# Writing the zero-padded q of an mLSTM cell on GpSimd instead of the scalar engine

## The edit

For sequences 2 to 7 GpSimd writes `q_heads` for all 128 partitions, as q times a column that is 1 on the head's 32 partitions and 0 on the others; four instructions of 128x256 for a sequence. The columns (`quad_of`) are made once on VectorE from the identity matrix. The memset of the ring's second half goes. Sequences 0 and 1 stay with ScalarE. All six new calls stand on GpSimd's list behind `rstd_x(1)` and before `finish_cell(0)`.

```diff
+        quad_of = sb("quad_of", [P, HALF], F32)
+        UNPOOLED = 2
@@ tensor: score(i, c)
-                pe.wait_ge(q_ready, i + 1)
+                if i < UNPOOLED:
+                    pe.wait_ge(q_ready, i + 1)
+                else:
+                    pe.wait_ge(q_pooled, i - UNPOOLED + 1)
@@ scalar: spread_heads(i)
                 if i == 0:
-                    act.wait_ge(zeroed, 2)
-                if i >= RING:
-                    act.wait_ge(scores, 2 * (i - RING) + 2)
+                    act.wait_ge(zeroed, 1)
@@ scalar: order of work
             copy_qk(6)
-            spread_heads(2)
             copy_qk(7)
-            spread_heads(3)
             floor_of(0)
-            spread_heads(4)
             decays(0, 0)
...
             decays(2, 1)
-            spread_heads(5)
             decays(3, 0)
-            spread_heads(6)
             decays(3, 1)
             floor_of(1)
-            spread_heads(7)
             decays(4, 0)
@@ gpsimd
-            def clear_heads():
-
-                pool.memset(q_heads[:, RING // 2:], 0.0).then_inc(zeroed, 1)
...
+            def spread_heads(i):
+
+                if i == UNPOOLED:
+                    pool.wait_ge(quads, 1)
+                pool.wait_ge(qk_ready, UNIT.index((False, i // 2)) + 1)
+                if i >= RING:
+                    pool.wait_ge(scores, 2 * (i - RING) + 2)
+                for r in range(HALF):
+                    ins = pool.tensor_scalar(q_heads[:, i % RING, :, r, :], qk[:, i, 0:KC, :], quad_of[:, r:r + 1], 0.0,
+                                             ALU.mult, ALU.add)
+                ins.then_inc(q_pooled, 1)
@@ gpsimd: order of work
             first_constants()
-            clear_heads()
             more_constants()
             gate_weights()
             rstd_x(0)
             copy_vals(0)
             copy_vals(1)
             rstd_x(1)
+            spread_heads(2)
+            spread_heads(3)
+            spread_heads(4)
+            spread_heads(5)
+            spread_heads(6)
+            spread_heads(7)
             finish_cell(0)
@@ vector: make_selectors()
+                dve.tensor_reduce(quad_of[:], ident_f[:].rearrange("p (r d) -> p r d", r=HALF), AX.X,
+                                  ALU.max).then_inc(quads, 1)
```

More of the change, by code:

```diff
@@ L189, in build_program @@
         masks = sem("masks")
+        quads = sem("quads")
         gate_q = sem("gate_q")
@@ L204, in build_program @@
         q_ready = sem("q_ready")
+        q_pooled = sem("q_pooled")
         w_tr = sem("w_tr")
```

## The computation

```python
def _mlstm_cell(q, k, v, ...):            # q = layernorm(x), k = v = ctx; 128 rows x 256
    ...                                   # gates, cumulative sums -> log_D
    D_mat = jnp.exp(log_D - max_log_D)
    qk = jnp.einsum('hsd,htd->hst', qh, kh) / np.sqrt(DH)
    C = qk * D_mat
    normalizer = jnp.maximum(jnp.abs(C.sum(axis=-1, keepdims=True)), jnp.exp(-max_log_D))
    h = jnp.einsum('hst,htd->hsd', C / (normalizer + EPS), vh)
    ...                                   # layer norm of h, times ln_scale
x = x + mlstm(layernorm(x), ctx, ctx)
x = x + ffn(layernorm(x))                 # 1.58-bit style linear, depthwise conv, silu, linear
```

## Baseline

| what | us |
|---|---|
| median of 3 executions | 118.07 |
| lowest of them | 117.5 |
| highest of them | 552.7 |
| span of the profiled execution, its slowest core (core 5) | 117.1 |
| spans of the 8 cores in it | 114.3 to 117.1 |
| TensorE matmul busy | 101.5 (87%) |
| VectorE busy | 90.2 (77%) |
| ScalarE busy | 95.8 (82%) |
| GpSimd busy | 54.1 (46%) |
| ScalarE `q_heads` copies, 32 of them | 13.2 |

### Profiler output for the unedited kernel

The page is one execution under the profiler, slowest core; times in us unless marked ns, Lnnn a source line. Parts: engine busy times, 40 slices in busy tenths (PEclk is TensorE's granted clock), DMA queues, the critical chain, the costliest instruction groups (busy, mean ns, idle before and its releaser), DMA issues.

```text
span 117.1 us, 2111 instructions; the slowest of 8 cores (114.3 to 117.1 us)
## 1 busy us (share of the span) xinstructions
PE 101.5 (87%) x675; PEld 74.1 (63%) x675; DVE 90.2 (77%) x242; ACT 95.8 (82%) x185; POOL 54.1 (46%) x97
## 2 busy tenths in 40 slices
PE   0806998999699999999999899898887899998990
PEld 0706886584363878449777547355655598997880
DVE  1515914294599998898999899999999999998141
ACT  0992339999999998993998998989999999996540
POOL 7807571000000275879696921764426749450700
PEclk9999999999999999999999999999999999999999
DMA  2979995100000000000000000000000000002222
GB/s 30 197 210 284 311 343 122 10 0 5 2 3 2 3 9 0 0 0 3 0 0 0 0 6 3 0 0 0 6 0 0 0 0 3 0 16 79 90 90 90
DMA packets 7186, 5.60 MB, mean 48 GB/s; under 512 B 2680, under 2 KB 6904, under 8 KB 7176
## 3 DMA queue, kind: packets, MB, share of 16 engines
q1 hardware_dynamic: 7072, 5.43, 16.1%
q10 hardware_dynamic: 104, 0.05, 0.5%
HBM read 4.39 MB, written 1.05 MB: 46 GB/s over the span
## 4 chain that ended last, share of the span: by engine, by line
PE 37%; DVE 31%; ACT 13%; DMA 6%; POOL 5%; issue 5%; ACTq 1%; DVEq 0%; POOLq 0%
ACT q_heads L793 7%; DMA hid<-in_fgate_w 6%; PE score L479 6%; PE bank L493 6%; DVE hid L1423 6%; PE bank L564 5%; DVE hid L1430 3%; PE bank L581 3%; PE bank L403 3%; DVE mx L1437 3%; DVE cmat L1315 3%; ACT qk L760 3%; DVE xn L1412 2%; PE hidden L527 2%; PE score L389 2%
## 5 line engine op out<-in xcount | busy, mean ns | idle before, releaser
L493 PEld LDWEIGHTS bank<-vals,cmat 128*128 128x128 f32 x128 | 15.3, 192 | 1.3 <-issue 0.5
L1103 POOL TENSOR_SCALAR ve<-mv 128x1 f32<-128x1 f32 (+2 forms) x14 | 3.0, 217 | 27.2 <-DVE mv L1359 24.4
L479 PE MATMUL score<-q_heads,qk 128*128 128x512 f32 x32 | 15.6, 603 | 0.0
L493 PE MATMUL bank<-vals,cmat 128*128 128x33 f32 x128 | 15.2, 273 | 0.0
L793 ACT ACTIVATE q_heads<-qk 32x256 f32<-32x256 f32 x32 | 13.2, 412 | 0.4
L527 PE MATMUL hidden<-xt,w1t 128*128 128x256 f16 (+1 forms) x64 | 11.5, 312 | 1.8 <-DVE hid L1430 1.1
L1158 POOL TENSOR_SCALAR tok<-tok,q 128x1024 f32<-128x1024 f32 x8 | 8.9, 1120 | 8.4 <-DVE q L1448 8.4
L1315 DVE SCALAR_TENSOR_TENSOR cmat<-score,decay 128x512 f32<-128x512 f32 x16 | 10.8, 683 | 2.1 <-ACT decay L844 1.8
L1104 POOL TENSOR_TENSOR rs<-ve,half_neg 128x1 f32<-128x1 f32 (+2 forms) x14 | 11.7, 834 | 1.2
L1153 POOL TENSOR_TENSOR hid<-hid,right 128x254 f32<-128x254 f32 (+1 forms) x9 | 7.2, 803 | 10.0 <-DVE hid L1423 10.0
L903 ACT ACTIVATE hq<-bank 128x512 f16<-128x512 f32 x16 | 9.3, 611 | 3.1 <-PE bank L564 3.0
(11 more groups left out here) (154 smaller groups left out, 259.6 us busy)
## 6 DMA issues: line engine op xcount, KB each, us to landing
x_in<-in_x SPq DMA_DIRECT2D x2, 512.0 KB, 9.5
ctx_rows<-in_ctx SPq DMA_DIRECT2D x2, 512.0 KB, 10.9
hid<-in_w SPq DMA_DIRECT2D x1, 1024.0 KB, 14.8
hid<-in_w SPq DMA_DIRECT2D x2, 512.0 KB, 12.7
out<-mid SPq DMA_DIRECT2D x2, 256.0 KB, 2.2
out<-mid SPq DMA_DIRECT2D x4, 128.0 KB, 1.7
keys<-parts SPq DMA_DIRECT2D x18, 2.0 KB
ln_row<-in_ln_scale SPq DMA_DIRECT2D x1, 128.0 KB, 7.1
```

Source lines behind the costliest of these rows:

```text
L479: pe.matmul(b_score[:, c, :], qk[:, i, KC + c, :], q_heads[:, i % RING, c].rearrange("p r s -> p (r s)"), start=True, stop=True).then_inc( ...
L493: mm = pe.matmul(b_cell[:, CELL * h:CELL * (h + 1)], cmat[:, i % 2, h // HALF, h % HALF, :], vals[:, i, h, :], start=True, stop=True)
```

## A guess before measuring

Bound: ScalarE ahead of the decay chain before about 30 us, TensorE and VectorE alternating from 31 us. A 1.6 us delay, early gain of 1.4 us already counted, less 0.4 us for overlap gave +1.2 us: 119.2 us, range 116.8 to 120.9.

## Measured

Change in run time: +5.7%.

The changed kernel took 124.92 us (median of 4, 124.22 to 125.65) against 118.16 us before (median of 4, one of which took 552.7 us; 16 later executions lie between 117.49 and 118.66): ratio 1.057, 95% interval 1.051 to 1.063. It is slower by 6.8 us, outside the range of the forecast.

What follows compares the result with a forecast made beforehand.

Steps and rivals of the forecast that it cites:

- this wait: On GpSimd, sequence 7's copy waits for the scores of sequence 3, until 41.0 us, ahead of the first finished cell.
- the first finished cell at 45.1 us: On GpSimd, the cell ends at 41.0 + 1.7 + 2.4 = 45.1 us; VectorE needs it at 43.56 us.
- that sum: First finished cell on GpSimd: 41.0 us scores end, 1.7 us sequence 7, 2.4 us cell, giving 45.1 us.
- The lead from the freed ScalarE: Before the first decay, copies of sequences 2 to 4 leave ScalarE, so later work starts about 1.4 us earlier.
- Four instructions were put at 1.7 us: GpSimd's writing of one sequence: four instructions at an estimated 0.42 us each, 1.7 us in all.
- waits that overlap: Behind the delayed cell, VectorE over 90% busy to 97 us makes up little; 0.4 us is taken back.
- The early gain: Before the first decay, TensorE no longer waits behind ScalarE's copies of sequences 2 to 4; about 1.4 us saved.
- The work that was to follow the gate matmuls: TensorE's work at 30.42 us can, without ScalarE's copies, follow the gate matmuls; about 1.4 us saved.
- The gate matmuls that the forecast had near 28.0 us: On TensorE, needing no more than the floor turn, they could start near 28.0 and end near 29.0 us.
- 2.6 for the stall: VectorE's wait for the delayed first cell, without the early gain, less the 0.4 us taken back for overlapping waits.
- its case to the other side: The delayed cell finds slack on VectorE and only the early gain stays: 116.7 us; faster by over 2% had chance 0.06.

## Looking back

### Why the prediction was wrong

The main cause of the 6.8 us is one item in GpSimd's fixed order, with the wait in front of it. The writing of sequence 7's padded q has to wait for the scores of sequence 3, takes 2.08 us itself, and was put in front of the first finished cell, for which VectorE's next item waits. VectorE stood still for 3.60 us, TensorE for 3.54 us, and TensorE's granted clock fell to half in that gap and stayed there for 10.2 us. Moving that one call behind the fourth cell, with all 24 instructions still on GpSimd, brought the kernel to 117.58 us from 124.92.

- **Where the change would hurt.** The forecast named this wait as the cause of a loss, and it was. The wait with four spare instructions, and nothing else, added to the kernel before gave 125.33 us against 118.10.
- **The size of the delay.** The forecast let VectorE have the first finished cell at 45.1 us, 1.6 us later than before (by its own figures 1.5, 45.1 for 43.56); it was 3.1 us (46.70 for 43.56). Three terms of that sum were off. The lead from the freed ScalarE was put at 1.4 us and was 0.7 us at the scores of sequence 3 (they ended at 41.68, not 41.0). From the end of the scores to GpSimd's start the forecast had nothing, and 0.51 us passed (41.68 to 42.19); behind the scores of sequences 1 and 2 it was 0.17 us each (34.80 to 34.97, 37.39 to 37.56), and no run shows why it was longer here. Four instructions were put at 1.7 us and took 2.08. These three make 1.6 us; the cell itself took 2.3 us, as forecast.
- **The clock.** This is the step that failed most. The sum counted a stall as its own length and put what an idle TensorE does to the work behind it at nothing. TensorE idled from 44.60 to 48.14 us; the granted clock went from 1.00 to 0.50 (2.4 to 1.2 GHz) between 46 and 47 us and was full again only between 57 and 58 us, although TensorE was busy without a break from 48.14 us. With 14 spare matmuls in the gap the stall of VectorE was 3.69 us, the clock stayed at 1.000 and the time was 120.99 us: 3.9 us of the loss is the clock. In the changed kernel's own profile the same 3.9 us lie between the values of sequence 3, 2.9 us late, and those of sequence 4, 6.8 us late. The Trainium skill, page "TensorE: Matmul & The Clock Gate", section "Part 1: The HAM clock gate (the "warmup" mystery)", says that a monitor of TensorE's activity lets either four or eight of every eight clock pulses pass, and that four is the state after idleness; the trace agrees, with 0.50 and 1.00 in whole windows and nothing between but in windows that hold a change.
- **What would be made up.** The forecast took 0.4 us off for waits that overlap. About 0.3 us was made up: of the 3.1 us by which VectorE's statistics were late, 2.9 had reached TensorE at the values of sequence 3 (48.14 for 45.27). With the clock kept up the kernel took 120.99 us against 118.10, which is 2.9 us too. Behind the values of sequence 4, 6.8 us late, nothing was made up.
- **The early gain.** It exists, and was put too high: with sequence 7 alone back on ScalarE the kernel took 117.11 us against 118.10, a gain of 1.0 us and not 1.4. The work that was to follow the gate matmuls started at 29.82 us for 30.42, only 0.6 us earlier. The gate matmuls that the forecast had near 28.0 us started at 28.80, for the exponents ahead of them were 0.8 us late themselves (the third matmul of the first one started at 27.67, against 26.90 before). They wait for small VectorE instructions that now run beside GpSimd's; the last section has these. That GpSimd's work is what slows them is argued from their overlap and not tested.

The sum as the runs give it: a gain of 1.0, a stall of 3.9 (120.99 less 117.11) and a clock loss of 3.9 (124.92 less 120.99) make +6.8 us. The forecast had a gain of 1.4, 2.6 for the stall and nothing for the clock, which make +1.2. So the clock is the largest miss, 3.9 of 5.7 us, and not the only one: without it the kernel took 120.99 us, just past the top of the forecast range, 120.9. Two smaller slips of the forecast change nothing: 118.07 and 1.2 make 119.3 and not 119.2, and its case to the other side, 116.7 us, lies below its own range, which starts at 116.8.

### What to carry to other kernels

Work that is moved to an idle engine brings its waits along. Before placing it, look for what stands behind the wait in that engine's list and who needs it: here five of the six calls together gained 1.0 us, and the sixth, placed before the first finished cell and not behind the fourth, cost 7.3 us. Price a stall of TensorE twice, once for its length and once for the half clock that may follow; where it can't be avoided, spare matmuls in the gap are cheap to try and here gave back 3.9 us. A freed engine gains only up to the next bound: 20 copies of 0.41 us, 8.2 us in all, taken off ScalarE left a gain of 1.0 us.

### What the runs showed of the hardware

- The fall and the return of the clock are not alike. By the window means of the changed kernel's slowest core it fell near 46.9 us, 2.3 us after TensorE's last matmul (44.60 us), and rose near 57.1 us, so it stayed at half through 9 us of unbroken work (from 48.14 us), 10.2 us in all.
- How soon it falls is not fixed. On the eight cores of the changed kernel, each with an idle gap of 3.5 to 3.6 us, the fall came 0.9 to 2.4 us after the last matmul. With the wait and four spare instructions added to the kernel before, the gap was 3.13 us on every core and the fall came 0.5 to 3.7 us after the last matmul; on core 1 TensorE was back at work from 46.89 us, and the clock fell near 47.5 us (0.75 in the window from 47 to 48) under the running matmuls. The stretch at half was 10.2 us on fourteen of these sixteen cores and 6.8 us on the other two.
- Idle gaps of 3.54 us and of 3.13 us both brought the clock down; in the run with spare matmuls in the gap no gap longer than 0.61 us was left behind 16 us, and it did not fall. A gap of 4.29 us near the start of the changed kernel (5.45 to 9.74 us) says nothing either way. The row shows 1.00 on both sides of it, but the matmuls behind it ran slowly: 16 of the gate's took 3.68 us from 12.17 us on, and 8 of the same form took 1.09 us from 17.40 us on. The row for the clock can't be relied on for the first 16 us.
- GpSimd and VectorE are slower side by side. GpSimd's 128x256 multiply by a column took 472 to 920 ns, median 478: eight took 3.82 us at 19.76 us, where VectorE did little, and four took 2.71 us at 37.56 us beside its work. VectorE's 32x256 cast took 0.28 us in the kernel before and 0.52 us with GpSimd writing q beside it, its 32x256 subtraction 0.41 and 0.57 us. Timeline of the changed kernel:

```profile
24.05 2.06 POOL L1121 TENSOR_SCALAR q_heads<-qk,quad_of 128x256 f32<-128x256 f32 x4 [0.47 <-ACT qk L767]
24.15 0.52 DVE L1296 CAST parts<-am 32x256 bf16<-32x256 f32 x1
...
24.70 0.57 DVE L1297 TENSOR_TENSOR rest<-am,parts 32x256 f32<-32x256 f32 x1
25.31 0.46 DVE L1298 CAST part<-rest 32x256 bf16<-32x256 f32 x1
25.80 0.58 DVE L1299 TENSOR_TENSOR parts<-rest,part 32x256 bf16<-32x256 f32 x1
```

The chain of these ended at 26.61 us, against 25.85 before. The second time, for sequences 4 to 7, it ran with GpSimd idle and took 0.28, 0.41, 0.28 and 0.42 us, as before. The Trainium skill, page "SBUF — State Buffer", section "SBUF: two separate sides", says that the two engines share a pair of ports under an exclusive lock, held for a whole instruction, and that a VectorE instruction takes part in it when it runs in a two-port mode or has two inputs in SBUF. The trace agrees in kind: each of the four slowed instructions overlaps one of GpSimd's, and none is slowed by more than 0.25 us, less than one of GpSimd's 0.48 us. No run here isolated it, and none shows in which mode the two casts ran.
